# Moving an output projection into the attention that runs ahead of it

**Trace summary.** How to read it: one execution, slowest core, us unless ns; L and a number is a source line. 1 busy time by engine, 2 the same in 40 slices (tenths; PEclk the granted TensorE clock), 3 DMA queues, 4 the chain that set the end, 5 groups by cost and what they waited for, 6 DMA issues and landing times.

```text
span 479.4 us, 8318 instructions
## 1 busy us (share of the span) xinstructions
PE 445.8 (93%) x2408; PEld 297.5 (62%) x2408; DVE 311.8 (65%) x1081; ACT 260.8 (54%) x669; POOL 199.4 (42%) x279
## 2 busy tenths in 40 slices
PE   3999798999999999999999999999899999999992
PEld 2766456666766766766666688754465666666561
DVE  5194997677777778799989725545564367223577
ACT  2544316667767767788878731076952276353122
POOL 2069507778787767722110001127701482231230
PEclk9999999999999999999999999999999999999997
DMA  8890260657746110010000029992200101110032
GB/s 257 210 291 17 46 202 5 90 87 92 111 76 80 44 45 3 1 45 3 2 0 0 3 93 391 313 382 71 68 22 23 33 33 56 45 37 20 23 102 96
DMA packets 35784, 42.15 MB, mean 88 GB/s; under 512 B 10176, under 2 KB 29760, under 8 KB 35232
## 3 DMA queue, kind: packets, MB, share of 16 engines
q1 hardware_dynamic: 34640, 38.64, 31.4%
q0 software_dynamic: 1104, 3.02, 1.8%
HBM read 27.22 MB, written 6.04 MB: 69 GB/s over the span
## 4 chain that ended last, share of the span: by engine, by line
PE 60%; DVE 17%; POOL 7%; issue 7%; ACT 5%; DMA 3%; SPq 0%; DVEq 0%; ACTq 0%; POOLq 0%
PE ps L1579 14%; PE ps L1593 8%; PE ps L1471 6%; PE ps L1254 5%; PE ps L226 4%; PE ps L233 4%; PE ps L1377 4%; PE ps L1326 3%; PE ps L225 3%; POOL EXP L909 3%; PE ps L1267 2%; DVE EXP L255 2%; ACT R L279 2%; PE ps L1495 2%; POOL sorted_rows L979 2%
## 5 line engine op out<-in xcount | busy, mean ns | idle before, releaser
L269 POOL TENSOR_SCALAR MB<-MB,ri 128x128 f32<-128x128 f32 (+1 forms) x128 | 69.8, 557 | 38.2 <-DVE ri L261 37.7
L279 ACT ACTIVATE MB<-MB,mx 128x128 f32<-128x128 f32 (+1 forms) x128 | 57.1, 447 | 44.3 <-DVE mx L246 44.1
L246 DVE CUSTOM_DVE_ANT_0 MB<-ps,tables 128x128 f32<-128x128 f32 (+1 forms) x128 | 40.4, 353 | 23.2 <-PE ps L226 23.0
L1579 PE MATMUL ps<-EXP,rope_feat 128*128 x120 | 54.2, 594 | 0.2 <-issue 0.2
L279 ACT ACTIVATE R<-R,mx 128x128 f32<-128x128 f32 (+1 forms) x128 | 49.1, 446 | 9.3 <-DVE mx L246 8.8
L733 DVE TENSOR_TENSOR MB<-MB,ps 128x512 f32<-128x512 f32 x23 | 15.8, 686 | 56.7 <-ACT MB L1231 29.7
L1231 ACT ACTIVATE MB<-ps 128x512 f32<-128x512 f32 x23 | 13.7, 597 | 61.4 <-PE ps L1579 61.3
L255 DVE COPY EXP<-ps 128x384 f32<-128x384 f32 x80 | 43.7, 548 | 2.2 <-PE ps L233 2.2
L880 POOL TENSOR_TENSOR rstd<-ve,half_neg 128x2 f32<-128x2 f32 x12 | 9.2, 768 | 78.1 <-DVE ve L489 78.1
L246 DVE CUSTOM_DVE_ANT_0 R<-ps,tables 128x128 f32<-128x128 f32 (+1 forms) x128 | 39.4, 353 | 2.3 <-issue 1.2
L1579 PEld LDWEIGHTS ps<-EXP,rope_feat 128*128 128x128 f32 x120 | 22.5, 190 | 24.3 <-issue 23.9
(11 more groups left out here) (252 smaller groups left out, 1027.9 us busy)
## 6 DMA issues: line engine op xcount, KB each, us to landing
EXP<-in_w_gu SPq DMA_DIRECT2D x8, 1024.0 KB, 11.3
R<-R SPq DMA_DIRECT2D x64, 64.0 KB, 2.0
EXP<-in_w_dn SPq DMA_DIRECT2D x8, 512.0 KB, 11.9
EXP<-in_w_nope SPq DMA_DIRECT2D x1, 2048.0 KB, 11.6
EXP<-in_w_o SPq DMA_DIRECT2D x1, 2048.0 KB, 14.2
EXP<-xn SPq DMA_DIRECT2D x16, 128.0 KB, 4.6
EXP<-EXP SPq DMA_DIRECT2D x16, 128.0 KB, 4.8
MB<-sorted_rows SPq DMA_DIRECT2D x15, 128.5 KB, 2.0
```

What stands on the lines that cost most here:

```text
L246: last = nc.vector.tensor_tensor_reduce(out=c.scr[l % c.scr_depth][:, lo:hi], in0=ps[:, c.banks[l % c.depth], lo:hi], in1=mask[:, lo:hi], ...
L269: last = nc.gpsimd.tensor_scalar(v[:, lo:hi], v[:, lo:hi], ri[:, at, k + q:k + q + 1], 1.0, ALU.mult, ALU.mult)
L279: last = nc.scalar.activation(c.prob[l % c.prob_depth][:, lo:hi], c.scr[l % c.scr_depth][:, lo:hi], ACT.Exp, bias=c.least(l, q), scale=-1. ...
L1579: last = mm_(ps[:, bank, :], rows(k), weight(m, k * 2 * FF + w * FF, FF), start=(k == 0), stop=(k == 1))
```

**Timings so far.**

| what | value |
|---|---|
| time, median of 3 runs (lowest to highest) | 481.15 us (480.52 to 483.46) |
| time of the profiled execution | 481.47 us |
| its span in the trace | 479.4 us |
| mean granted TensorE clock, of full speed | 0.991 |
| PE busy, share of the span | 445.8 us, 93% |
| PEld busy | 297.5 us, 62% |
| DVE busy | 311.8 us, 65% |
| ACT busy | 260.8 us, 54% |
| POOL busy | 199.4 us, 42% |
| chain that ended last, by engine | PE 60%, DVE 17%, POOL 7%, issue 7%, ACT 5%, DMA 3% |

**Computes.**

```python
x = L0_attn_hidden_states
xn = _layernorm(x, axis=-1)
s = _L0_attn_ref(xn, ...)          # first attention; ends in the output projection
g = _silu(_L0_ffn_ref(xn, ...))    # second attention: softmax(q k_shared) v_shared, 16 heads
x = x + s * g
xn = _layernorm(x, axis=-1)
s = _L1_attn_ref(xn, ...)          # k = xn @ W_z.T + b_z, xn @ W_h.T + b_h, scan over time
g = _silu(_L1_ffn_ref(xn, ...))    # router xn @ router_w.T, one of 8 experts, shared expert
x = x + s * g

# _L0_attn_ref, its last lines
x = jnp.einsum('bhst,btc->bhsc', attn, kv)
x = jnp.einsum('bhsc,hdc->bhsd', x, out_absorb)
x = x.transpose(0, 2, 1, 3).reshape(b, s, NH * VH)
return x @ wo.T
```

**Patch.** The output projection's products are issued inside the second attention, one product for each unit: pair 0 in units 5 to 20, pair 1 in units 24 to 39, pair 2 in units 44 to 59, and pair 3 between the last steps of the attention. All pairs accumulate in bank 7, so the scores rotate through three banks instead of four. ScalarE copies pairs 0 to 2 out of PSUM into `sres` in SBUF; pair 3 is read from PSUM. The four iterations of the second attention are written out on each engine, and the clearing of `stand`, which the loop needed, is gone. The SiLU is four instructions instead of one. VectorE norms a pair behind the next pair's sum. Behind the attention TensorE's order of transposes, recurrent inputs and router is new, and the shared expert's weights are loaded behind two of the experts instead of five.

```diff
@@ -166,6 +165,8 @@
         ysum = RD[:, 2048:3072]
         scr4 = [RD[:, 3072 + k * WIDE:3072 + (k + 1) * WIDE] for k in range(4)]
         prob4 = [RD[:, 4608 + k * WIDE:4608 + (k + 1) * WIDE] for k in range(4)]
+        sres = R2[:, 6656:8704]
+        OUT_FROM = (5, 24, 44)
         vsh = MB[:, 2304:2560].rearrange("p (t c) -> p t c", t=NT)
         small = sb("small", [P, 32, NT])
         oneh = MB[:, 4608:4736].rearrange("p (t h) -> p t h", h=NH)
@@ -221,7 +222,7 @@
             (j, b), u = c.place(l), i * c.U + l
             if not (first and l < c.depth):
                 pe.wait_ge(c.s_mx, u - c.depth + 1)
-            bank = ps[:, c.banks[l % c.depth], :]
+            bank = ps[:, c.banks[u % c.depth], :]
             nc.tensor.matmul(bank[:, 0:P], c.q_of(odd, j, 2 * b), c.k_of(j, b, P), start=True, stop=True)
             nc.tensor.matmul(bank[:, P:WIDE], c.q_of(odd, j, 2 * b + 1), c.k_of(j, b, S), start=True, stop=True)\
                 .then_inc(c.s_S, 1)
@@ -240,11 +241,9 @@
             dve.wait_ge(c.s_S, u + 1)
             if not (first and l < c.scr_depth):
                 dve.wait_ge(c.s_P, u - c.scr_depth + 1)
-            if not isinstance(i, int):
-                nc.vector.memset(stand[:, l:l + 1], 0.0)
             for q, (lo, hi) in enumerate(((0, P), (P, WIDE))):
                 last = nc.vector.tensor_tensor_reduce(
-                    out=c.scr[l % c.scr_depth][:, lo:hi], in0=ps[:, c.banks[l % c.depth], lo:hi], in1=mask[:, lo:hi], scale=1.0, scalar=BIG,
+                    out=c.scr[l % c.scr_depth][:, lo:hi], in0=ps[:, c.banks[u % c.depth], lo:hi], in1=mask[:, lo:hi], scale=1.0, scalar=BIG,
                     op0=ALU.add, op1=ALU.min, accum_out=c.least(l, q))
             last.then_inc(c.s_mx, 1)
@@ -284,14 +283,7 @@
         mla = Core("mla", 2, lambda l: (l % 2, l // 2), lambda odd, j, t: qh[odd][j][:, t * P:(t + 1) * P],
                    lambda j, b, w: (kT, kTB)[j][:, b * S:b * S + w], by_step(mx), lambda l: probT4[l % 4], (0, 1), scr, prob, "s_scaled")
         gat = Core("gat", 4, lambda l: (l % 4, l // 4), lambda odd, j, t: QS[:, j // 2, t * P:(t + 1) * P],
-                   lambda j, b, w: kz[:, j % 2, b * S:b * S + w], by_step(mx), lambda l: probT8[l % 8], (0, 1, 6, 7), scr4, prob4)
-
-        def loop(eng, iters, body):
-
-            body(0, True, False)
-            with eng.Fori(1, iters - 1) as i:
-                body(i, False, False)
-            body(iters - 1, False, True)
+                   lambda j, b, w: kz[:, j % 2, b * S:b * S + w], by_step(mx), lambda l: probT8[l % 8], (0, 1, 6), scr4, prob4)
 
         QB = (5, 6)
         AB = (7, 4)
@@ -431,7 +423,7 @@
                 load(signal, dst[:, 0:2048].rearrange("p (k c) -> p k c", k=DK), gu.rearrange("(k p) c -> p k c", p=P))
                 load(signal, dst[:, 2048:FX].rearrange("p (k c) -> p k c", k=4), dn.rearrange("(k p) c -> p k c", p=P))
             order = (0, 1, 2, 6, 7, 3, 4, 5)
-            for e in order[:5]:
+            for e in order[:2]:
                 if e == 0:
                     eng.wait_ge(sem("s_yT"), 8)
                     eng.wait_ge(sem("s_slot"), 4 * NB)
@@ -440,7 +432,7 @@
             weights(SH, a["w_shared_gu"], a["w_shared_dn"], "s_wsh")
             for k, name in enumerate(("ln_w", "ln_b")):
                 load("s_ln1", ln1[:, k, :], a[name].unsqueeze(0).broadcast_to([P, D]))
-            for e in order[5:]:
+            for e in order[2:]:
                 weights(EXP[:, e * FX:(e + 1) * FX], a["w_gu"][e], a["w_dn"][e], "s_wexp")
 
             for k in range(NBLK):
@@ -643,7 +635,7 @@
                 rv = ri.rearrange("p a t -> p (a t)").rearrange("p (t j) -> p t j", t=4)
                 nc.vector.reciprocal(rv, v[:, :, :, HD]).then_inc(sem("s_yrecip"), 1)
                 dve.wait_ge(sem("s_yrecip"), 2 * i + h + 1)
-                tt(y[:, 4 * h:4 * h + 4, ds(i * 4 * HD, 4 * HD)].rearrange("p t (j c) -> p t j c", j=4), v[:, :, :, 0:HD],
+                tt(y[:, 4 * h:4 * h + 4, i * 4 * HD:(i + 1) * 4 * HD].rearrange("p t (j c) -> p t j c", j=4), v[:, :, :, 0:HD],
                    rv.unsqueeze(3).broadcast_to([P, 4, 4, HD]), ALU.mult).then_inc(sem("s_yn"), 1)
                 dve.wait_ge(sem("s_yn"), 2 * i + h + 1)
@@ -661,16 +653,22 @@
                         dve_turned(dve, gat, i * gat.U + l, l, 4 * i + 2)
                     heads_normed(i, 0)
                     heads_normed(i, 1)
-            loop(dve, 4, bodyg)
-            dve.wait_ge(sem("s_g0"), 1)
+            for i in range(4):
+                bodyg(i, i == 0, i == 3)
+            dve.wait_ge(sem("s_sres"), 3)
 
             for k in range(4):
                 v = slice(2 * k, 2 * k + 2)
-                dve.wait_ge(sem("s_sp"), k + 1)
-                link(tt(y[:, v, :], ps[:, 6 + k % 2, :].rearrange("p (t c) -> p t c", t=2), y[:, v, :], ALU.mult))
+                dve.wait_ge(sem("s_g0"), k + 1)
+                if k == 3:
+                    dve.wait_ge(sem("s_sp"), 4)
+                src = sres[:, k * 512:(k + 1) * 512] if k < 3 else ps[:, 7, :]
+                link(tt(y[:, v, :], src.rearrange("p (t c) -> p t c", t=2), y[:, v, :], ALU.mult))
                 tell(tt(x_res[:, v, :], x_res[:, v, :], y[:, v, :], ALU.add), "s_spr")
+                if k >= 1:
+                    normed_rows(k - 1, 4 + k, "s_xn1")
                 variance(k, x_res)
-                normed_rows(k, 5 + k, "s_xn1")
+            normed_rows(3, 8, "s_xn1")
 
             def k_rows(h):
@@ -1128,6 +1126,9 @@
                 for l in range(gat.U):
                     if l % 4 == 2 and not (first and l < 3):
                         fourth_turned(4 * i + (l - 3) // 4, (l - 3) % 8, first and l < 11)
+                    for k, at in enumerate(OUT_FROM):
+                        if i * gat.U + l == at + 2 * NP:
+                            projected(k)
                     if not first or l >= OVER:
                         act_exp(act, gat, i, l, first)
                     if l == 14:
@@ -1137,9 +1138,16 @@
                 if last:
                     fourth_turned(4 * i + 3, 7, False)
                     copy_heads(i, 1)
-            loop(act, 4, bodyg)
-            act.wait_ge(sem("s_yn"), 2 * 4)
-            A(y[:, :, :], y[:, :, :], ACT.Silu).then_inc(sem("s_g0"), 1)
+
+            def projected(k):
+                act.wait_ge(sem("s_sp"), k + 1)
+                A(sres[:, k * 512:(k + 1) * 512], ps[:, 7, :], ACT.Copy).then_inc(sem("s_sres"), 1)
+
+            for i in range(4):
+                bodyg(i, i == 0, i == 3)
+            for k in range(4):
+                act.wait_ge(sem("s_yn"), 7 + k // 2)
+                A(y[:, 2 * k:2 * k + 2, :], y[:, 2 * k:2 * k + 2, :], ACT.Silu).then_inc(sem("s_g0"), 1)
 
 
             turned_rows("s_xT1", "s_xnT1")
@@ -1385,8 +1393,6 @@
                         pe.wait_ge(mla.s_mx, u - 1)
                     if u == UNITS:
                         pe.wait_ge(sem("s_slot"), 1)
-                    if u == UNITS + 3:
-                        pe.wait_ge(sem("s_xbank_read"), NP * NB + 1)
                     pe_scores(pe, gat, 0, u - UNITS, True)
                 if u < UNITS:
                     if l < 2:
@@ -1452,27 +1458,40 @@
                         four_heads(i - 1, l // 4 + 2, l % 4)
                     if l in (1, 9) and not first:
                         heads_back(i - 1, l // 8)
+                    for k, at in enumerate(OUT_FROM):
+                        if at <= u < at + 2 * NP:
+                            attended(k, (u - at) // NP, (u - at) % NP)
                 if last:
                     four_heads(i, 2, 0)
                     four_heads(i, 2, 1)
+                    for m in range(4):
+                        attended(3, 0, m)
                     heads_back(i, 0)
                     for l in (13, 14, 15):
                         pe_turn(pe, gat, i * gat.U + l, l, lambda: turned_read(i, l - 2))
-                    pe.wait_ge(gat.s_mx, gat.U * 4 - 1)
-                    out_projection(0, 0)
+                    for m in range(4, NP):
+                        attended(3, 0, m)
                     four_heads(i, 3, 0)
                     four_heads(i, 3, 1)
-                    out_projection(0, 1)
+                    for m in range(2):
+                        attended(3, 1, m)
                     heads_back(i, 1)
-
-            def out_projection(k, q):
-                t = 2 * k + q
-                for n in range(NP):
-                    last = mm_(ps[:, 6 + k % 2, q * D:(q + 1) * D], xcT[:, n, t * P:(t + 1) * P], wo_abs[:, n, :],
-                               start=(n == 0), stop=(n == NP - 1))
-                if q == 1:
-                    last.then_inc(sem("s_sp"), 1)
-            loop(pe, 4, bodyg)
+                    for m in range(2, NP):
+                        attended(3, 1, m)
+
+            def attended(k, q, n):
+
+                t = (2 * k + q) * P
+                if q == 0 and n == 0:
+                    if k == 0:
```

(45 more changed lines are left out.)

**Outcome.** Change in run time: +0.42%.

The kernel after takes 483.37 us (median of 20 runs, 480.97 to 485.27) beside 480.94 us for the kernel before (20 runs). The ratio is 1.0042, with a 95% interval of 1.0025 to 1.0059: about 2.0 us slower, with an interval of 1.2 to 2.8 us.

A forecast was written before the change was run, and what follows sets the result against it. TensorE was taken to be close to its limit, with gain only from its idle time being filled. Attention and tail +11 us and the earlier recurrent inputs -12.5 us gave -1.5 us net: 479.5 us, range 472 to 486.

The forecast's parts named there:

- The attention and its tail grow by 11 us: Second attention and tail: 20.7 us of products moved in, less 7 and 2.5 us filling idle time, add 11 us.
- 7 for TensorE's idle time: Second attention, 48 units: visible idle of 3.7 us; true slack estimated at 7 us because recorded matmuls overlap.
- 2.5 for waits in the tail: Attention's tail: the last pair's products fill waits of the chain for VectorE, estimated at 2.5 us.
- The reverse case: Second attention: slack only 3.7 us, taken back by three score banks; attention +18 us, about 487 us; slower by over 1%: 0.24.
- The recurrent inputs begin about 10 us behind the heads instead of 22: Behind the attention: four tiles normed some 9 us after the heads, recurrent inputs about 10 us after instead of 22.3.
- They themselves take as long as before: Recurrent inputs behind the attention: their duration stays unchanged, so the earlier start saves about 12.5 us.

**Why the prediction was wrong.**

The prediction was 479.5 us, 1.5 us faster, with a range of 472 to 486 us. The time, 483.37 us, lies in the range, but the kernel became 2.0 us slower. The prediction added +11 us for the attention and -12.5 us for the stretch between the attention and the recurrent inputs, and put everything behind at nothing. The traces show +10.5 us (75.84 to 86.33), -11.5 us (22.14 to 10.67), +2.5 us for the recurrent inputs and the router (15.26 to 17.79), and -0.5 us for the rest. The main cause of the outcome is that TensorE had little time to spare for the products moved into the attention, which so took 10.5 us more (42 products, 18.1 us of its work, lengthened it by 13.8), and that of the 11.5 us gained behind it 2.5 were lost again to matmuls at half the clock.

- **The attention and its tail grow by 11 us.** Right in the sum, 10.5, and partly by luck. The prediction put in all 20.7 us and took off 7 for TensorE's idle time and 2.5 for waits in the tail. But the tail had held one pair's products before; it now holds ten of the last pair's sixteen, and the other six, 2.6 us, run behind the attention, so 18.1 us were added. With 42 products left out, so that as many lay in the attention as before, it took 72.50 us instead of 86.31, and the kernel 468.18 us instead of 483.01: 13.8 of the 18.1 us lengthened it, and 4.3 cost nothing, where the prediction had estimated 7. The remaining 3.3 us (75.84 to 72.50) are a gain that it did not name; the kernel before with its loops written out and three score banks had 1.6 of them.
- **The reverse case, three banks taking back the slack, with about 487 us.** It did not occur: that same kernel, with three banks and the projection left behind the attention, took 480.74 us, 0.9995 of the kernel before (0.994 to 1.005).
- **The recurrent inputs begin about 10 us behind the heads instead of 22.** Right: 10.67 us. The prediction counted 12.5 us of gain from it, and 11.5 were measured.
- **"They themselves take as long as before."** This is the step that failed. From the first recurrent input to the experts' ranks (the tokens' places among the rows sorted by expert) it took 17.8 and 18.0 us in two executions, against 15.26 before. The prediction saw that idle time opens behind the attention and priced it as waiting alone. TensorE stood idle for 3.16 us and 2.48 us with four transposes between, its granted clock fell from 1.00 to 0.50, and eight rows of matmuls took 6.68 us where the next eight of the same shape took 3.60. With five filler matmuls in those idle stretches the clock stayed at 1.00 and the stage took 14.78 us; so the clock, and not the weight loads beside it, made it longer.
- **A limit that the prediction left out.** The stage got 3.2 us shorter with the clock up, but the kernel by less: the five fillers took 1.9 us off the whole in the trace, and the median was 482.88 us against 483.01, no difference that could be told from nothing. The experts' weights are loaded when the attention has freed their memory. The loads start at the attention's end, 10.5 us later than before, and move about 390 GB/s for some 40 us. With the fillers the scatter that sorts the rows ran beside them: its pieces took 4.6 us in the median from issue to landing, against 2.7 us with four experts' loads held back until it had landed, and TensorE waited 2.05 us for one of them. With the fillers, the router's matmuls spread as before and two experts' loads held back, the clock was at 1.00 all through the stage, but TensorE then waited 1.72 us for the loads that had been held, and the kernel stayed at 1.0033 of the kernel before (1.0007 to 1.0059). So in both cases a wait that goes back to the loads took back 1.9 us, of 3.6 and 2.6 us gained ahead of it. No run shows the kernel with neither wait, so what the clock is worth in the whole was not measured.

What stays open: from the end of the first attention on, the traces account for 1.0 to 1.2 us of the 2.0. Some 0.6 us more lie outside the recorded span: the time exceeds the span by 2.65 us on average in the 20 executions of the kernel after, and by 2.04 us in 57 of the kernel before; why is not known. Up to the end of the first attention the programs do the same work, and that point lay between 205.0 and 208.7 us in different executions.

**What to carry to other kernels.**

Work moved onto the same engine is not hidden by the other engines' work around it. Price it by that engine's recorded idle time in the new place, and expect to hide somewhat more: here 2.4 us were recorded idle, and of 18.1 us of products 4.3 (24%) were hidden and 76% paid. Then look at what the move leaves behind: a gap in TensorE's work costs the wait, and here also 2.5 us of slower matmuls behind it. And ask what else starts at the boundary that moves; here it was the weight loads, and they moved with it.

**What the runs showed of the hardware.**

- TensorE's clock fell not only behind waits. In one execution with five filler matmuls behind the attention it fell from 1.00 to 0.50 at about 312 us, though TensorE's rows had shown no gap since 301.68 us, in the router's 128x8 matmuls and the small transposes between them: 16 rows of router matmuls took 1.85 us, the next 16 took 2.79, and eight rows of the recurrent inputs behind them 6.09 us instead of 3.6. In other executions the clock stayed at 1.00 through the same matmuls.
- Where the clock fell varied between executions of nearly the same program: in one drop of about 10 us behind the idle stretch ahead of the recurrent inputs, or in a shorter one there and a second behind the router's matmuls. From the first recurrent input to the ranks it took 17.8 to 18.1 us in either case.
- A 128x256 float32 product, 0.43 us, inserted where TensorE was recorded at 97% busy, cost 0.33 us (13.81 us for 42): the recorded busy share overstates how full the engine is.
